# First attention of a two-layer gated Flamingo block: the keys' bias as a one-row product, key heads masked for both column blocks at once

## The chip, the cores and the metric

The kernel runs on one core of a Trainium2 chip. The metric is the device time of one execution in microseconds (us), the median of several runs. TensorE is written PE (its weight loads PEld), VectorE DVE, ScalarE ACT, GpSimd POOL and SyncE, which issues most transfers, SP.

## The reference

Two layers, each a gated cross attention and a gated feed-forward part over 16 sequences of 64 tokens with 256 features. Only the first attention is touched by the change; cut to that:

```python
x = x + tanh(g_xattn[0]) * L0_xattn(layernorm(x), ctx)     # then routed experts, second attention, second experts

def L0_xattn(x, cond, wq, bq, wkv, bkv, wp, bp):           # 16 heads of 16 features
    q = qdq(x) @ qdq(wq).T + bq                            # qdq: round to int8 steps per row
    kv = cond @ wkv.T + bkv
    k, v = split(kv, 2, axis=-1)
    attn = softmax(q_heads @ k_heads.T / sqrt(16))
    o = attn @ v_heads
    return qdq(o) @ qdq(wp).T + bp
```

## The kernel before

The 1024 tokens are eight tiles of 128 rows, worked on as four pairs of tiles (256 tokens, four sequences). Each engine has one program, written out by hand, and the engines are kept in step by semaphores: the class Stage counts, for each PSUM bank, how often it was filled (`filled`, `wait_full`) and emptied (`empty`, `wait_emptied`, `claim`). All work on an engine is in the order in which it is written.

The first attention is pipelined by pairs. A "front" turns one pair's tokens and context and makes queries, keys and values; `attend0` makes scores, softmax, output and projection of one pair. The head of the program is the front of pair 0 alone; then a loop of three iterations does `attend0` of pair i together with the front of pair i+1; a tail does the last pair without a front.

The order within one loop iteration, by engine:

- PE: scores of pair i (L1234; 8 products, 16 instructions), token and context transposes of pair i+1 (L1160), transposes of the first tile's probabilities, `queries` and `keys` of pair i+1 (L1167), transposes of the second tile's probabilities, transposes of the queries, the products of probabilities and values (L1259, 64 instructions), `values` of pair i+1 (L1167, 16 instructions), transposes of the quantised output (`ointT`), and the projection `y` (L1167).
- ACT: exponential of the first tile (L902), copies of the turned tokens and context, exponential of the second tile, four copies of turned probabilities (L852), the copy of the turned queries, then `key_heads` (L884), then the copy of `ointT`, on which `y` waits.
- DVE: bias and residual add of the pair before (L1768 to L1775), maximum and subtraction for each of four score banks (L1743, L1744), queries (L1711 to L1716), output divided by its sums (L1752, L1753), its quantisation (L1643 to L1653, the last of which releases the `ointT` transposes), values (L1725), then `y`.

`key_heads` turns the keys of a pair, which lie in PSUM bank 5 as two blocks m of 128 features (partitions) by 256 keys, into `kT_heads`: for each block m and each of its eight heads h a copy of the block in which only the 16 partitions of head h are not zero, so that one product of 64 query rows gives the scores of eight heads. The mask `headmask` is a factor for each partition. The keys' bias is added in the same activation, as `bk_heads`, which POOL makes once (L715) from the two columns `bk_col` and the mask. That is 16 activations of 128x256 for each pair.

`keys` is four products (two blocks m, two halves k of the features); a product of fp32 operands is two PE instructions in the trace. The small constants, among them the two transfers of `bk_col`, share one semaphore, `loaded["small"]`. ACT waits for it ahead of the gates' tanh (L868), and then for `bkheads_ready` ahead of everything else in the first attention, the first `copy_ctxT` included.

Of the kernel before, what the change touches and what calls it, by code (L numbers as in the profile page):

```python
# [11 lines left out]
ALU = mybir.AluOpType  # L12
ACT = mybir.ActivationFunctionType
X_AXIS = mybir.AxisListType.X

P = 128
# [2 lines left out]
QMAX = 127.0  # L19
QFLOOR = 1e-8  # L20
LOWEST = -3.0e38
N_SMALL = 11
N_CONSTS = 27
ATTN0_STEPS = 16
FACTORS_BY_PAIR = ((0, 1), (2, 3, 4, 5), (6, 7, 8, 9))
# [79 lines left out]
def flamingo_two_layers(nc, x, ctx_tokens, g_xattn, g_ffn, l0x, l0f, l1x, l1f, out):  # L105
    B, S, D = x.shape
    T = B * S
    NT = T // P
    KD = D // P
    H0 = 16  # L110
    DH = D // H0
    HB = P // DH
# [27 lines left out]
    with ExitStack() as stack:  # L140
        def sb(name, shape, dt=F32):
            return stack.enter_context(nc.sbuf_tensor(name, shape, dt))

        def sem(name):
            return stack.enter_context(nc.semaphore(name))

        psum = [stack.enter_context(nc.psum_tensor(f"bank{b}", [P, 512], F32)) for b in range(8)]
# [5 lines left out]
        ones = sb("ones", [P, P])  # L153
        ones_bf = sb("ones_bf", [P, P], BF16)
        before_bf = sb("before_bf", [P, P], BF16)
        headmask = sb("headmask", [P, HB])
# [16 lines left out]
        class Shared:  # L173
# [79 lines left out]
        wkv0T = proj.carve([P, KD, 2 * D])  # L253
# [9 lines left out]
        hot_row = proj.carve([P, K1 * NT, P], BF16)  # L263
        proj.at = after_rows
        ha = proj.carve([P, 2, 2 * R])
        bk_col = sb("bk_col", [P, KD])
        bk_heads = sb("bk_heads", [P, KD, HB])
        router = sb("router", [P, KD, E])
        conf_raw = sb("conf_raw", [E, D])
        confT = sb("confT", [P, KD, E])  # L270
# [17 lines left out]
        kT_heads = att.carve([P, KD, 4, HB * S]).rearrange("p m b (h s) -> p m b h s", h=HB)  # L288
# [54 lines left out]

        turned = Shared("turned", 8 * D)
        kT = turned.carve([P, KD, 2 * P])
        ctxT = turned.carve([P, KD, 4, 2, S])
        xnT = turned.carve([P, KD, 2 * P])
        turned.next_tenants()
# [51 lines left out]
        loaded = {n: sem(f"{n}_loaded") for n in (  # L400
            "wq0", "wkv0", "small", "wp0", "l1_weights", "ffn0", "base1", "late1", "factors1_gate", "factors1_up")}
# [5 lines left out]
        xint_ready, q_ready, kheads_ready, v_ready = (  # L407
            sem(n) for n in ("xint_ready", "q_ready", "kheads_ready", "v_ready"))
        probs_ready = sem("probs_ready")
        oint_ready, xn_ready, xn_stored = sem("oint_ready"), sem("xn_ready"), sem("xn_stored")  # L410
        ctx_copied, max_ready, bkheads_ready = sem("ctx_copied"), sem("max_ready"), sem("bkheads_ready")
        xn1_ready, nmax_ready, p1_ready = sem("xn1_ready"), sem("nmax_ready"), sem("p1_ready")
        best_ready, score_exp_ready, chosen_ready, sums_ready, slots_ready, bids_exp_ready, z_ready = (
            sem(n) for n in ("best_ready", "score_exp_ready", "chosen_ready", "sums_ready", "slots_ready", "bids_exp_ready",
# [31 lines left out]
        attn0_head = banks.stage(sum(front0, []))  # L446
# [80 lines left out]
        def bcast(vec, n):  # L527

            return vec.rearrange("(a n) -> a n", a=1).broadcast_to([P, n])

        @block.sync
        def _(sp):
# [6 lines left out]
            def load_ctx(i):  # L539
# [5 lines left out]
            small = [  # L545
                (gates_raw[:, 0, :], bcast(g_xattn, 2)), (gates_raw[:, 1, :], bcast(g_ffn, 2)),
                (bq_bc[:, :], bcast(l0x["bq"], D)), (bp_bc[:, :], bcast(l0x["bp"], D)),
                (bv_bc[:, :], bcast(l0x["bkv"][D:2 * D], D)),
                *((bk_col[:, m:m + 1], l0x["bkv"][m * P:(m + 1) * P].rearrange("(p a) -> p a", a=1)) for m in range(KD)),
                (router[:, :, :], l0f["router_w"].rearrange("(k p) e -> p k e", p=P)),  # L550
                (conf_raw[:, :], l1f["conf_W"]), (confb_bc[:, :], bcast(l1f["conf_b"], E)),
                (wealth_bc[:, :], bcast(l1f["expert_wealth"], E)),
            ]
# [82 lines left out]
            for pair in range(QUADS - 2):  # L636
                stage, i = of_pair(pair)
# [25 lines left out]
        def _(pool):  # L663
# [45 lines left out]
            def rstd_of(n):  # L709
# [1 line left out]
                pool.tensor_tensor(rstd[:, :], var_eps[:, :], minus_half[:, :], ALU.pow).then_inc(rstd_ready, 1)  # L711

            rstd_of(1)
            pool.wait_ge(loaded["small"], 16 * N_SMALL)
            pool.tensor_tensor(bk_heads[:, :, :], bk_col[:, :].rearrange("p (m a) -> p m a", a=1).broadcast_to([P, KD, HB]),  # L715
                               headmask[:, :].rearrange("p (a h) -> p a h", a=1).broadcast_to([P, KD, HB]), ALU.mult
                               ).then_inc(bkheads_ready, 1)
            rstd_of(2)

            def scatter(slots, n):  # L720
# [129 lines left out]
        def _(act):  # L850
# [18 lines left out]


            act.wait_ge(consts_ready, N_CONSTS)
            act.wait_ge(bkheads_ready, 1)

            def copy_ctxT(stage, i):
                stage.wait_full(act, "ctxT", i)
# [1 line left out]
                copy(ctxT[:, :, :, 0, :], src).then_inc(ctx_copied, 1)  # L877
                stage.empty(copy(ctxT[:, :, :, 1, :], src), "ctxT")

            def key_heads(stage, m, i):  # L880

                stage.wait_full(act, "kT", i)
                for h in range(HB):
                    ins = act.activation(kT_heads[:, m, :, h, :], psum[5][:, bass.ts(m, 2 * P)].rearrange("p (b s) -> p b s", b=4),  # L884
                                         ACT.Identity, bias=bk_heads[:, m, h:h + 1], scale=headmask[:, h:h + 1])
                    if m == KD - 1 and h == HB - 1:
                        stage.empty(ins, "kT")
                    else:
                        ins.then_inc(kheads_ready, 1)
# [14 lines left out]
            def attend0(stage, i, front):  # L904
                exps(stage, i, 0)
                if front:
                    copy_xintT(stage, i)
                    copy_ctxT(stage, i)
                exps(stage, i, 1)
                for s in range(2):  # L910
                    for m in range(2):
                        stage.wait_full(act, f"pT{s}{m}", i)
                        stage.empty(copy(probsT[:, s, bass.ts(m, 512)], psum[2 * s + m][:, :]), f"pT{s}{m}")
                if front:
                    copy_qT(stage, i)
                    for m in range(KD):
                        key_heads(stage, m, i)
                stage.wait_full(act, "ointT", i)
                stage.empty(copy(ointT[:, :, :, :], psum_bf[3][:, 0:512].rearrange("p (a k t) -> p a k t", a=2, k=KD)), "ointT")

            copy_ctxT(attn0_head, 0)
            for m in range(KD):
                key_heads(attn0_head, m, 0)
            copy_xintT(attn0_head, 0)
            copy_quantised("wpT", "sp", wp0T, sp_bc, (0, 1), 2)
            copy_qT(attn0_head, 0)
# [226 lines left out]
        def _(pe):  # L1153
# [36 lines left out]
            def context_T(stage, i, pair):  # L1190
                pe.wait_ge(ctx_loaded, pair * 16 + 16)
                transposes(stage, "ctxT", i, psum[6], [ctx_in[:, s, bass.ts(k, P)] for k in range(KD) for s in range(2)], ident)

            def keys(stage, i):
                stage.wait_emptied(pe, "ctxT", i)
                stage.claim(pe, "kT", i)
                for m in range(KD):
                    ins = product(psum[5][:, bass.ts(m, 2 * P)],
                                  [(wkv0T[:, k, bass.ts(m, P)], ctxT[:, k, :, 0, :]) for k in range(KD)])
                stage.filled(ins, "kT")  # L1200

            def values(stage, i):
# [23 lines left out]
            def attend0(stage, i, front, pair):  # L1226
                of_front(Stage.wait_emptied, pe, "qT", stage, attn0, i)
                of_front(Stage.wait_emptied, pe, "kT", stage, attn0, i)
                pe.wait_ge(kheads_ready, pair * (H0 - 1) + (H0 - 1))
                for s in range(2):  # L1230
                    for m in range(KD):
                        stage.claim(pe, f"s{s}{m}", i)
                        for b in range(2):
                            ins = pe.matmul(psum[2 * s + m][bass.ts(b, S), :], qT[:, m, bass.ds(s * P + b * S, S)],  # L1234
                                            kT_heads[:, m, 2 * s + b, :, :], start=True, stop=True)
# [37 lines left out]

            context_T(attn0_head, 0, 0)
            prologue.wait_emptied(pe, "wkvT1")
            keys(attn0_head, 0)
            values(attn0_head, 0)
            tokens_T(attn0_head, 0, 0)
# [859 lines left out]
```

## Time and profile before

| | us |
|---|---|
| median of 3 runs | 580.39 |
| lowest and highest | 576.41, 581.02 |
| the profiled execution's own time | 581.78 |
| its span, first to last instruction | 579.8 |

The mean granted clock of TensorE in the profiled execution was 0.890 of full speed. All times in rows are from the start of the span. The first attention fills about the first 123 us; the loop's three iterations start at about 34.5, 55.9 and 77.2 us (first score product), the tail at 98.7 us.

### The profile page before, as it was taken

To read this page: it belongs to the slowest core of one execution; us is meant where nothing else is said; L and a number is where in the kernel's file an instruction comes from. 1 tells how busy PE (TensorE), PEld (TensorE's weight loads), DVE (VectorE), ACT (ScalarE), POOL (GpSimd) and SP (SyncE) were. 2 spreads that over 40 slices of the span, in tenths; PEclk is the share of its full clock that TensorE was granted. 3 is DMA by queue.
4 is the path that set the end of the run, shared out by engine and by line. 5 is a ranking of instruction groups with operands and counts; after the bars stand their busy time and mean duration, and the time that the engine had idled before them with its cause. 6 is when DMAs were issued, how large, how long until landed. Compare 5 with 4: busy or idle time off the path is not lost.

```text
span 579.8 us, 9431 instructions
## 1 busy us (share of the span) xinstructions
PE 456.1 (79%) x2639; PEld 355.1 (61%) x2640; DVE 314.9 (54%) x711; ACT 251.1 (43%) x554; POOL 198.3 (34%) x193
## 2 busy tenths in 40 slices
PE   3588968637987889146886599967999999999980
PEld 2446746526544445035664488856888888888870
DVE  5875686475221222346566545716666666667750
ACT  2537756213222223213343127645566666666640
POOL 4100000010860000435000100027688888888732
PEclk9969999658898999658999659985999999999995
DMA  7990000013597221359920124455555555555513
GB/s 225 337 360 15 18 0 1 0 52 113 183 375 235 72 69 54 90 113 222 206 59 2 53 93 187 162 186 200 149 164 164 162 166 165 163 163 162 155 19 90
DMA packets 39526, 78.29 MB, mean 135 GB/s; under 512 B 4617, under 2 KB 31249, under 8 KB 39441
## 3 DMA queue, kind: packets, MB, share of 16 engines
q0 software_dynamic: 11840, 45.36, 28.1%
q1 hardware_dynamic: 27664, 32.67, 17.0%
q8 instruction: 11, 0.18, 0.1%
q14 instruction: 11, 0.08, 0.1%
HBM read 58.22 MB, written 20.84 MB: 136 GB/s over the span
## 4 chain that ended last, share of the span: by engine, by line
PE 63%; DVE 12%; ACT 9%; issue 7%; DMA 6%; POOL 1%; POOLq 0%; DVEq 0%; SPq 0%; ACTq 0%
PE bank L1167 16%; PE bank L1543 12%; PE bank L1160 12%; PE bank L1339 6%; ACT att L884 5%; PE bank L1534 4%; PE bank L1535 3%; DMA rings<-expert_inputs 3%; PE bank L1489 2%; PE bank L1491 2%; PE bank L1490 2%; DMA x_and_xn<-in_x 2%; DVE wB_parts L1926 1%; PE bank L1259 1%; PE bank L1234 1%
## 5 line engine op out<-in xcount | busy, mean ns | idle before, releaser
L711 POOL TENSOR_TENSOR rstd<-var_eps,minus_half 128x8 f32<-128x8 f32 x4 | 6.6, 1661 | 172.2 <-DVE var_eps L1688 172.2
L1339 PE MATMUL bank<-region,small_rings 128*128 (+1 forms) x96 | 52.4, 632 | 6.8 <-issue 5.7
L1160 PE MATMUL bank<-ident,rings 128*128 128x128 f32 x166 | 32.2, 300 | 29.9 <-issue 20.8
L802 POOL TENSOR_TENSOR early<-early 128x512 f32<-128x512 f32 (+1 forms) x46 | 52.0, 1154 | 7.8 <-ACT early L1076 7.2
L1543 PE MATMUL bank<-base_down_hi,hidT_hi 128*128 128x320 f32 x161 | 53.5, 333 | 1.2 <-DVE hidT_lo L2079 1.2
L2043 DVE TENSOR_TENSOR early<-bank,proj 128x512 f32<-128x512 f32 (+1 forms) x92 | 52.8, 616 | 2.3 <-PE bank L1535 1.8
L1160 PEld LDWEIGHTS bank<-ident,early 128*128 128x128 f32 x241 | 30.5, 153 | 32.1 <-issue 22.9
L1543 PE MATMUL bank<-base_down_lo,hidT_hi 128*128 128x320 f32 x161 | 49.7, 309 | 0.0
L1543 PE MATMUL bank<-base_down_hi,hidT_lo 128*128 128x320 f32 x161 | 49.7, 309 | 0.0
L1160 PE MATMUL bank<-ident,early 128*128 128x128 f32 x241 | 39.4, 297 | 11.9 <-POOL tile_expert L671 9.2
L794 POOL DMA_INDIRECT sum_rows<-yrow,add_ids x23 | 37.1, 1613 | 23.9 <-DVE yrow L2067 21.1
L1160 PEld LDWEIGHTS bank<-ident,rings 128*128 128x128 f32 x166 | 21.2, 153 | 34.2 <-issue 26.4
L783 POOL DMA_INDIRECT rings<-token_rows,gather_ids x23 | 23.2, 1008 | 55.2 <-DVE wB_parts L1926 48.6
L852 ACT ACTIVATE proj<-bank 128x512 f32<-128x512 f32 (+3 forms) x48 | 24.8, 534 | 34.5 <-PE bank L1160 22.6
L1534 PE MATMUL bank<-wB_parts,xaT_hi 128*128 x92 | 38.5, 418 | 1.2 <-DVE xaT_lo L2048 1.2
L852 ACT ACTIVATE hidT_hi<-bank 128x512 fp32r<-128x512 f32 (+1 forms) x46 | 24.8, 542 | 27.2 <-PE bank L1160 27.2
L1535 PE MATMUL bank<-wB_parts,xaT_lo 128*128 x92 | 35.0, 381 | 0.0
L956 ACT ACTIVATE early<-bank 128x256 f32<-128x256 f32 x24 | 9.2, 384 | 58.9 <-PE bank L1339 58.9
L2079 DVE TENSOR_TENSOR hidT_lo<-bank,hidT_hi 128x512 fp32r<-128x512 f32 (+1 forms) x46 | 28.5, 620 | 9.2 <-ACT hidT_hi L852 9.2
L1880 DVE COPY rings<-bank 128x256 f32<-128x256 f32 x24 | 10.2, 425 | 39.2 <-PE bank L1160 39.2
L1543 PEld LDWEIGHTS bank<-base_down_hi,hidT_hi 128*128 128x128 f32 x161 | 30.3, 188 | 1.7 <-issue 1.7
L884 ACT ACTIVATE att<-bank,bk_heads,headmask 128x256 f32<-128x256 f32 x64 | 29.7, 623 | 3.9 <-PE bank L1167 3.9
(277 smaller groups left out, 1105.2 us busy)
## 6 DMA issues: line engine op xcount, KB each, us to landing
base_rows<-proj SPq DMA_DIRECT2D x8, 896.0 KB, 3.6
region<-in_L_ffn_gate_B POOLq DMA_DIRECT2D x2, 1792.0 KB, 16.3
region<-in_L_ffn_up_B POOLq DMA_DIRECT2D x2, 1792.0 KB, 33.4
rings<-expert_inputs SPq DMA_DIRECT2D x24, 128.0 KB, 2.1
expert_outputs<-yrow SPq DMA_DIRECT2D x24, 128.0 KB, 1.7
expert_inputs<-yrow SPq DMA_DIRECT2D x2, 1024.0 KB, 8.0
region<-in_L_ffn_gate_w SPq DMA_DIRECT2D x2, 1024.0 KB, 8.9
region<-in_L_ffn_up_w SPq DMA_DIRECT2D x2, 1024.0 KB, 9.9
```

Source lines behind the costliest of these rows:

```text
L794: pool.indirect_dma_start(sum_rows, bass.IndirectOffsetOnAxis(ap=add_ids[:, t:t + 1], axis=0), yrow[:, t % 2, :], None, compute_op=ALU.add ...
L802: pool.tensor_tensor(hid[:, t % 2, lo:hi], act_g[:, t % 2, lo:hi], hid[:, t % 2, lo:hi], ALU.mult).then_inc(hid1_ready, 1)
L852: return act.activation(dst, src, ACT.Copy)
L884: ins = act.activation(kT_heads[:, m, :, h, :], psum[5][:, bass.ts(m, 2 * P)].rearrange("p (b s) -> p b s", b=4), ACT.Identity, bias=bk_he ...
L1160: ins = pe.transpose(out[0:blk.shape[1], at:at + rows], blk, idt[0:rows, 0:rows])
L1167: ins = pe.matmul(out, lhsT, rhs, start=(n == 0), stop=(n == len(pairs) - 1))
L1339: ins = pe.matmul(psum[bank][:, 0:2 * F0], xT[:, s, k, :], wgu0[:, bass.ds(e * (KD * 2 * F0) + k * 2 * F0, 2 * F0)], start=(k == 0), stop= ...
L1534: pe.matmul(out, xaT_hi[:, g % 2, a, :], wB1_r[:, cols], start=True, stop=False)
L1535: stage.filled(pe.matmul(out, xaT_lo[:, g % 2, a, :], wB1_r[:, cols], start=False, stop=True), f"{name}{half}_{g}")
L1543: ins = pe.matmul(psum[6][:, at:at + R + D], h[:, f, :], w[:, f, at:at + R + D], start=(f == 0 and w is down_hi and h is hidT_hi), stop=(f ...
L2043: stage.empty(tt(dst[:, g % 2, lo:hi], psum[2 * half + a][:, 0:hi - lo], gu_rows[:, g % 2, a, lo:hi], ALU.add), f"{name}{half}_{g}")
L2079: stage.empty(tt(hidT_lo[:, lo:hi, :], psum[4 + half][:, 0:(hi - lo) * P].rearrange("p (f t) -> p f t", f=hi - lo), hidT_hi[:, lo:hi, :].b ...
```

## The change

The keys' bias is loaded as one row, `bk_row`, into partition 0 of the tile `kT`, which the first attention doesn't use otherwise; one transfer of one row takes the place of two of a column each (`N_SMALL` 11 to 10). `keys` gets, for each block m, one more product with one row of contraction: the bias row as weights against a row of 256 ones. `key_heads` then has no bias, and covers both blocks m in one activation of 128x512, eight for each pair. POOL's `bk_heads` and ACT's wait for it are gone. PE waits for the small constants ahead of the first `keys`, and for the count of the key heads by the new number.

```diff
-        bk_col = sb("bk_col", [P, KD])
-        bk_heads = sb("bk_heads", [P, KD, HB])
+        bk_row = kT[0:1, 0, :]
@@ sync
-                *((bk_col[:, m:m + 1], l0x["bkv"][m * P:(m + 1) * P].rearrange("(p a) -> p a", a=1)) for m in range(KD)),
+                (bk_row, l0x["bkv"][0:D].rearrange("(a n) -> a n", a=1)),
@@ gpsimd, between rstd_of(1) and rstd_of(2)
-            pool.wait_ge(loaded["small"], 16 * N_SMALL)
-            pool.tensor_tensor(bk_heads[:, :, :], bk_col[:, :].rearrange("p (m a) -> p m a", a=1).broadcast_to([P, KD, HB]),
-                               headmask[:, :].rearrange("p (a h) -> p a h", a=1).broadcast_to([P, KD, HB]), ALU.mult
-                               ).then_inc(bkheads_ready, 1)
@@ scalar
-            act.wait_ge(bkheads_ready, 1)
-            def key_heads(stage, m, i):
+            def key_heads(stage, i):
                 stage.wait_full(act, "kT", i)
                 for h in range(HB):
-                    ins = act.activation(kT_heads[:, m, :, h, :], psum[5][:, bass.ts(m, 2 * P)].rearrange("p (b s) -> p b s", b=4),
-                                         ACT.Identity, bias=bk_heads[:, m, h:h + 1], scale=headmask[:, h:h + 1])
-                    if m == KD - 1 and h == HB - 1:
+                    ins = act.activation(kT_heads[:, :, :, h, :], psum[5][:, :].rearrange("p (m b s) -> p m b s", m=KD, b=4),
+                                         ACT.Identity, scale=headmask[:, h:h + 1])
+                    if h == HB - 1:
                         stage.empty(ins, "kT")
@@ tensor
+            ones_row = ones[0:1, :].rearrange("p (a t) -> p a t", a=1)
             def keys(stage, i):
                 stage.wait_emptied(pe, "ctxT", i)
                 stage.claim(pe, "kT", i)
                 for m in range(KD):
                     ins = product(psum[5][:, bass.ts(m, 2 * P)],
-                                  [(wkv0T[:, k, bass.ts(m, P)], ctxT[:, k, :, 0, :]) for k in range(KD)])
+                                  [(wkv0T[:, k, bass.ts(m, P)], ctxT[:, k, :, 0, :]) for k in range(KD)]
+                                  + [(bk_row[:, bass.ts(m, P)], ones_row.broadcast_to([1, 2, P]))])
                 stage.filled(ins, "kT")
@@ tensor, attend0
-                pe.wait_ge(kheads_ready, pair * (H0 - 1) + (H0 - 1))
+                pe.wait_ge(kheads_ready, pair * (HB - 1) + (HB - 1))
@@ tensor, head
             prologue.wait_emptied(pe, "wkvT1")
+            pe.wait_ge(loaded["small"], 16 * N_SMALL)
             keys(attn0_head, 0)
```

## Rows read from the trace of the kernel before

**Rows 1.** The page's chain that ended last, its shares by line.
```profile
PE bank L1167 16%; PE bank L1543 12%; PE bank L1160 12%; PE bank L1339 6%; ACT att L884 5%; PE bank L1534 4%; PE bank L1535 3%; DMA rings<-expert_inputs 3%; PE bank L1489 2%; PE bank L1491 2%; PE bank L1490 2%; DMA x_and_xn<-in_x 2%; DVE wB_parts L1926 1%; PE bank L1259 1%; PE bank L1234 1%
```

**Rows 2.** The chain in order of time, second iteration: start, us, what.
```profile
63.29 2.29 PE bank L1167 x12
...
67.63 6.55 ACT att L884 x15
74.69 0.72 ACT rings L852
```

**Rows 3.** Timeline of PE, second iteration: start, us, engine, line, operation.
```profile
63.13 0.60 PE L1167 MATMUL bank<-proj,rings 128*128 128x256 bf16 x4
63.59 1.99 PE L1167 MATMUL bank<-turned,proj 128*128 128x256 f32 x8
65.42 1.04 PE L1160 MATMUL bank<-ident,att 128*128 128x128 f32 x8
...
66.82 3.30 PE L1259 MATMUL bank<-att 128*64 128x34 f32 x64
70.05 3.72 PE L1167 MATMUL bank<-proj,turned 128*128 128x256 f32 x16
73.70 0.40 PE L1160 MATMUL bank<-ident_bf,rings 128*128 128x128 bf16 x4
```

**Rows 4.** Timeline of DVE, second iteration: the end of the output's quantisation.
```profile
73.22 0.43 DVE L1653 TENSOR_SCALAR rings<-rings 128x512 bf16<-128x512 f32 x1
```

**Rows 5.** Timeline of ACT in the second iteration, then PE and ACT in the tail.
```profile
62.45 1.08 ACT L852 ACTIVATE turned<-bank 128x512 f32<-128x512 f32 x2
...
67.50 7.42 ACT L884 ACTIVATE att<-bank,bk_heads,headmask 128x256 f32<-128x256 f32 x16
...
118.33 0.61 PE L1160 MATMUL bank<-ident_bf,rings 128*128 128x128 bf16 x4 [3.58 <-DVE rings L1653]
118.98 0.60 ACT L852 ACTIVATE rings<-bank 128x512 bf16<-128x512 bf16 x1 [9.37 <-PE bank L1160]
```

**Rows 6.** Groups by line and form, 14 to 122 us: busy us, mean ns.
```profile
L884 ACT ACTIVATE att<-bank,bk_heads,headmask 128x256 f32<-128x256 f32 x64 | 29.7, 623 | 3.9 <-PE bank L1167 3.9
...
L852 ACT ACTIVATE att<-bank 128x512 f32<-128x512 f32 x16 | 8.7, 589 | 1.6 <-PE bank L1160 1.6
...
L852 ACT ACTIVATE proj<-bank 128x256 f32<-128x256 f32 x1 | 0.4, 385 | 0.5 <-PE bank L1183 0.5
```

**Rows 7.** Timeline of the head, the front of pair 0.
```profile
14.15 0.21 ACT L868 ACTIVATE gates<-gates_raw 128x4 f32<-128x4 f32 x1 [1.16 <-DMA wealth_bc<-in_L_ffn_expert_wealth]
...
16.46 1.09 ACT L852 ACTIVATE turned<-bank 128x512 f32<-128x512 f32 x2 [2.11 <-POOL bk_heads L715]
...
17.69 3.75 PE L1167 MATMUL bank<-turned,proj 128*128 128x256 f32 x8 [4.09 <-ACT turned L852]
...
26.80 0.40 PE L1160 MATMUL bank<-ident_bf,rings 128*128 128x128 bf16 x4 [1.75 <-DVE rings L1707]
...
28.69 0.69 ACT L852 ACTIVATE rings<-bank 128x512 bf16<-128x512 bf16 x1
...
29.54 0.29 DVE L1663 TENSOR_SCALAR small_rings<-ident,wscale 128x128 f32<-128x128 f32 x1
...
30.67 0.48 DVE L1711 SCALAR_TENSOR_TENSOR rings<-bank,qscale,proj 128x256 f32<-128x256 f32 x1 [0.84 <-PE bank L1167]
...
34.48 5.72 PE L1234 MATMUL bank<-att,rings 128*64 128x512 f32 x16 [0.97 <-ACT rings L852]
```

**Rows 8.** Stretches: us, busy time by engine, granted TensorE clock, DMA share, GB/s.
```profile
36.50:38.50 2.00, 2.00 (x6) 0.48 (x4) 1.68 (x3) 0.00 (x0) 0.00 (x0) 0.50 1.09 386
38.50:40.20 1.70, 1.70 (x10) 0.36 (x7) 1.67 (x3) 0.55 (x1) 0.00 (x0) 0.95 1.09 386
...
107.00:109.00 2.00, 1.99 (x9) 1.66 (x10) 0.00 (x0) 1.53 (x3) 0.00 (x0) 0.50 0.00 0
```

**Rows 9.** Timeline of PE, the tail's products of probabilities and values.
```profile
108.91 5.84 PE L1259 MATMUL bank<-att 128*64 128x34 f32 x64
```

More of the change, by code:

```diff
@@ L21 @@
 LOWEST = -3.0e38
-N_SMALL = 11
+N_SMALL = 10
 N_CONSTS = 27
@@ L410, in flamingo_two_layers @@
         oint_ready, xn_ready, xn_stored = sem("oint_ready"), sem("xn_ready"), sem("xn_stored")
-        ctx_copied, max_ready, bkheads_ready = sem("ctx_copied"), sem("max_ready"), sem("bkheads_ready")
+        ctx_copied, max_ready = sem("ctx_copied"), sem("max_ready")
         xn1_ready, nmax_ready, p1_ready = sem("xn1_ready"), sem("nmax_ready"), sem("p1_ready")
@@ L915, in attend0 @@
                     copy_qT(stage, i)
-                    for m in range(KD):
-                        key_heads(stage, m, i)
+                    key_heads(stage, i)
                 stage.wait_full(act, "ointT", i)
@@ L921, in _ @@
             copy_ctxT(attn0_head, 0)
-            for m in range(KD):
-                key_heads(attn0_head, m, 0)
+            key_heads(attn0_head, 0)
             copy_xintT(attn0_head, 0)
```

## The prediction

> **What bounds the kernel now.** I read the shares of the chain that ended last first: the masked key heads on ACT (L884) stand there with 5% of the span, some 29 us in four pairs [rows 1]. That invites the thought that whatever ACT saves there the kernel saves. So I then read that chain in order of time for one iteration of the loop [rows 2]: it runs through PE's queries and keys, PE's and ACT's turning of probabilities, the key heads, and then one ACT copy, that of the turned quantised output (ointT), on which the projection waits. The third view is the timeline of the same iteration by engine, to see what else that copy waits for. On PE, queries, keys, transposes, the products with the values and the values of the next pair follow without a gap from 63.13 to 73.8 [rows 3]; DVE's quantisation of the output ends at 73.22 + 0.43 = 73.65 [rows 4], and PE turns it from 73.70 to 74.10 [rows 3]. The ACT copy starts at 74.69 [rows 2]. So two chains reach the copy almost together: the key heads end there about 0.6 us after PE's turned output is ready. The iteration is bound by PE first, then by PE and DVE beside ACT, and ACT is only just the later.
>
> **The change part by part, inside the loop (three iterations).**
>
> *The bias products, added.* Eight key instructions start at 63.59 and the next work on PE at 65.42: 1.83 / 8 = 0.229 us each [rows 3]. Two more fp32 products of the same 256 columns are four more instructions: 4 x 0.229 = +0.92. They lie in the gapless stretch of PE, ahead of the second tile's transposes, the products with the values and `values`; the DVE quantisation that follows from those products moves with them, and so does ointT. All of it is on the path. No row has a product of one row of contraction this wide. From below: the bf16 queries, which stream the same 256 columns, take (63.59 - 63.13) / 4 = 0.115 each [rows 3], so 4 x 0.115 = 0.46. Nothing can come out below that, since the columns still have to pass. From above: the first keys took 3.75 / 8 = 0.47 each [rows 7], so 1.88. I take 0.92, the nearest row in shape, type and place.
>
> The Trainium skill has a rule that speaks against the change here. Its page "TensorE: Matmul & The Clock Gate", section "Why this matters for your kernels", says that a single product with 32 rows of contraction takes as long as one with 128. No run here shows that. By it the one row saves nothing, the four instructions cost the 0.92 and the sum below stays; by the lower end the sum would be about 1.4 us lower (0.46 in each of three iterations).
>
> *The key heads, shortened.* Sixteen of them take from 67.50 to the copy at 74.69 [rows 2, 5]: 7.19 / 16 = 0.449 apart. Copies from PSUM last 589 ns for 512 elements and 385 for 256 [rows 6], 0.80 ns for an element, so 256 elements more cost 0.204. Two copies of 128x512 back to back take 1.08 [rows 5], so start 1.08 - 0.59 = 0.49 apart. The 0.449 of a key head less 0.204 is 0.245 that doesn't go by size; the same for the copy is 0.49 - 0.41 = 0.08. The difference, 0.165, I put down to the two operands read for each partition, mask and bias; one of them goes, 0.08. A new activation is then 0.49 + 0.08 = 0.57 from the next, eight take 4.6, and ACT saves about 2.6 a pair. Ends: 0.49 each if the mask costs nothing (saves 3.3); 0.653 if the whole fixed part stays (saves 2.0); 0.90 if the wide form costs twice the narrow one (saves nothing).
>
> *What of that counts.* The copy of ointT can't start before PE has turned the output. In the tail, where ACT waits for PE alone, it starts at 118.98, 0.04 after PE's end at 118.33 + 0.61, and takes 0.60 [rows 5]. In the iteration that would be done at 74.10 + 0.04 + 0.60 = 74.74 against 74.69 + 0.72 = 75.41 [rows 2]. So only 0.67 of the 2.6 is on the path; the rest is ACT waiting for PE. With the keys' 0.92 the key heads start at 68.4 and end at 73.0, the turned output is there at 75.0: ACT has 2.0 to spare and comes back on the path only if an activation takes over (75.0 - 68.4) / 8 = 0.82.
>
> An iteration: +0.92 - 0.67 = +0.25, three of them +0.75.
>
> **The head.** ACT's first context copy waited 2.11 for POOL's bk_heads [rows 7]; without it, it starts at 14.4, after the tanh, instead of 16.46. Keys then start about 15.6 instead of 17.69, and take 3.75 + 4 x 0.47 = 5.6, to 21.2 instead of 21.4: the bias products eat what the wait gave. Key heads run from 21.2 to 25.9 instead of 28.7. Then the copy of the turned tokens no longer follows them but PE's turning, done at 26.80 + 0.40 = 27.2, which waits for DVE [rows 7], and DVE is untouched; the copy starts 1.45 earlier than its 28.69. The next user but one is DVE with the queries at 30.67, which waited 0.84 for PE; but DVE was busy with the second weight until 29.54 + 0.29 = 29.83 [rows 7]. So 0.8 of the 1.45 arrives, and the first scores start near 33.7 instead of 34.48. They ran at a granted clock of 0.50, the 1.2 GHz level, which rose about 38.5, after products without a break since 34.48 [rows 7, 8]. If the rise comes as much earlier, the 0.8 is kept; if it comes at the same time, half of it is, as the work of the earlier start was done at half speed. I take -0.6. The new wait of PE for the small constants costs nothing: ACT waits for the same semaphore ahead of the tanh, and the keys need ACT's copies after it [rows 7]; behind it on PE only keys and values are queued. If this cover were gone it would cost PE the time until the last small transfer, which lands before 14.15. POOL's removed 0.2 us and one transfer issue less on SP's queue have no one waiting: the loads behind them are used later, by the layers after.
>
> **Sum.** +0.75 - 0.6 = +0.15 on the profiled execution's 581.78, that is 581.9. That execution is 1.4 above the median; against the median of 580.39 I expect 580.5. From the ends: bias products at 0.46 and head at -0.8 give 3 x (0.46 - 0.67) - 0.8 = -1.4, so 579.0; bias products at 1.3, between full and half clock, and head at -0.4 give +1.5, so 581.9. For the forecast alone I keep 578.5 to 582.5.
>
> **The rivals.**
>
> *The wide activation costs as much as two narrow ones, slower.* Place: key heads on ACT in the loop; it decides from 0.82 us each. Then ACT is again the later at ointT, the 0.67 is not gained and each iteration pays the whole 0.92: 3 x 0.92 = +2.8, less 0.2 in the head, 583.0. For it: the narrow form is 0.245 dearer than its size explains, for a reason that I only put down to the operands. Against it: 512-element copies of the same ACT cost 1.5 times those of 256, not twice [rows 6]. Chance 0.08.
>
> *The chain's word is taken: the whole saving counts.* Four times 2.6 less three times 0.92 gives -7.6, so 572.8. Against it stand DVE's end at 73.65 and PE's at 74.10 [rows 3, 4]. Chance 0.03.
>
> *The clock falls elsewhere.* In the tail TensorE was granted 0.50 [rows 8] and the products with the values took 5.84 [rows 9], against 3.30 in the iteration [rows 3]. The change shifts every gap of PE: ahead of the projection it gets 0.67 shorter, and the dense part 0.92 longer. If the tail is spared, 2.5 less: 578.0, chance 0.14. If one iteration's products with the values fall to the 1.2 GHz level instead, 2.5 more: 583.0, chance 0.09. The trace can't say which; the three runs before lie 4.6 apart.
>
> *The one-row product is cheap.* At 0.46 instead of 0.92 the forecast becomes 579.2; inside its range. Chance 0.08.
>
> **How the numbers follow.** The forecast has the remaining chance, 0.58. Its range with the cheap product holds 0.66; taking in both clock cases and the dear activation, and 1 us for the uncertainty of a median of runs that spread over 4.6, 577.0 to 584.0 holds at least 8 in 10. A measurement here can tell about 1% from no change, 5.8 us: below 574.6 is the chain's case (0.03) and a spared clock with a low draw (0.03); above 586.2 is dear activation and fallen clock together, 0.05. The rest, 0.89, is within 1%.
>
> **What the profile after would show.** Key heads x32 of 128x512 at about 0.57 apart, eight in 4.6, and behind them ACT idle about 2 us until PE's turned output: right; no idle there: the dear activation. Twelve key instructions in the loop over about 2.75 instead of 1.83: right; 2.3: the cheap product. The distance from one iteration's projection to the next about 0.25 longer than before. The first scores near 33.7, ACT's first context copy near 14.4 with no wait for POOL. What would make the forecast wrong: ACT not waiting at ointT, PE's gap ahead of the second tile's transposes hiding the bias products, or a granted clock that differs over several stretches after the first attention.

## The result and the profile after

| | before | after |
|---|---|---|
| median, us | 580.14 (4 runs, 576.41 to 581.02) | 591.17 (4 runs, 590.41 to 593.1) |
| ratio, 95% interval | | 1.0177 [1.0140, 1.0214] |
| the profiled execution's own time | 581.78 | 591.77 |
| its span and clock | 579.8, 0.890 | 589.8, 0.891 |

The kernel became 11 us slower; 580.5 was forecast, with a range of 577.0 to 584.0. The mean clock is the same. Runs of the kernel before lie mostly near 580.5 or near 585.5, and the ratios, here and below, are those on record, formed from fast runs, so that a ratio and the quotient of two medians differ by up to 0.34%.

First, where the 10.1 us between the two profiled executions lie. Two marks cut the span: DVE's start of the normalisation behind the first attention, and GpSimd's first gather (POOL, an indirect transfer) of the first experts' outputs.

| | before | after | difference |
|---|---|---|---|
| up to the normalisation | 126.58 | 128.44 | +1.86 |
| from there to the first gather (router, first experts) | 110.86 | 116.41 | +5.55 |
| from there to the end | 342.3 | 345.0 | +2.7 |

So the part that the diff edits gives the smallest share, and more than half comes between the marks, where no edited line runs. The last row is no fixed part of the change: in a second profile of the same kernel (e8 below) it is 342.9, 0.6 above before.

**The attention.** PE's timeline after, the head first, then the second iteration, answers to [rows 3, 7].

```profile
16.35 2.05 PE L1159 MATMUL bank<-turned,proj 128*128 128x256 f32 x4 [2.85 <-ACT turned L847]
18.32 1.22 PE L1159 MATMUL bank<-ones,turned 1*128 1x256 f32 x2
19.47 2.08 PE L1159 MATMUL bank<-turned,proj 128*128 128x256 f32 x4
...
63.13 0.60 PE L1159 MATMUL bank<-proj,rings 128*128 128x256 bf16 x4
63.59 1.13 PE L1159 MATMUL bank<-turned,proj 128*128 128x256 f32 x4
64.66 0.69 PE L1159 MATMUL bank<-ones,turned 1*128 1x256 f32 x2
65.28 1.13 PE L1159 MATMUL bank<-turned,proj 128*128 128x256 f32 x4
66.34 0.69 PE L1159 MATMUL bank<-ones,turned 1*128 1x256 f32 x2
66.97 1.09 PE L1152 MATMUL bank<-ident,att 128*128 128x128 f32 x8
68.42 3.30 PE L1254 MATMUL bank<-att 128*64 128x34 f32 x64
```

From the first key product to the transposes it is 66.97 - 63.59 = 3.38 us, where it was 1.83: +1.55 an iteration. A one-row product takes 0.62 from its start to the next start, where two instructions with 128 rows would take 0.46, and the four full ones ahead of it take 1.07 instead of 0.92: the change of shape costs on both sides, 0.775 for each product in all. The weight loads (PEld) show where it goes, here after and then e11 below, which has a product of all 128 rows in the same place:

```profile
64.65 0.29 PEld L1159 LDWEIGHTS bank<-ones,turned 1*128 1x128 f32 x2 [0.33 <-issue]
65.28 0.73 PEld L1159 LDWEIGHTS bank<-turned,proj 128*128 128x128 f32 x4 [0.33 <-issue]
```

```profile
63.55 0.41 PEld L1161 LDWEIGHTS bank<-ident,turned 128*128 128x128 f32 x2
63.98 0.84 PEld L1161 LDWEIGHTS bank<-turned,proj 128*128 128x128 f32 x4
```

With equal shapes the weights of the next product load 0.22 us ahead of it, under the product before (63.55 and 63.77, 63.98 and 64.20). At each change of shape PEld is idle for 0.33 us, and the load starts with its product (64.65 and 64.66, 65.28 and 65.28).

ACT's timeline after, in the same two stretches, answers to [rows 5, 7], and DVE's last quantisation to [rows 4].

```profile
15.02 0.21 ACT L863 ACTIVATE gates<-gates_raw 128x4 f32<-128x4 f32 x1 [2.13 <-DMA wealth_bc<-in_L_ffn_expert_wealth]
15.13 1.07 ACT L847 ACTIVATE turned<-bank 128x512 f32<-128x512 f32 x2
22.73 4.74 ACT L878 ACTIVATE att<-bank,headmask 128x512 f32<-128x512 f32 x8 [6.53 <-PE bank L1159]
...
69.11 4.75 ACT L878 ACTIVATE att<-bank,headmask 128x512 f32<-128x512 f32 x8
75.74 0.60 ACT L847 ACTIVATE rings<-bank 128x512 bf16<-128x512 bf16 x1 [1.89 <-PE bank L1152]
```

```profile
74.82 0.43 DVE L1649 TENSOR_SCALAR rings<-rings 128x512 bf16<-128x512 f32 x1
```

Eight key heads take 4.75, and then ACT waits 1.89 us for PE's turned output: the saving on ACT is there, and not on the path. The chain after answers to [rows 1, 2] and says the same: the key heads have left its shares by line, and in the iteration PE alone stands ahead of the copy.

```profile
PE bank L1159 20%; PE bank L1152 12%; PE bank L1539 12%; PE bank L1335 6%; PE bank L1530 4%; DMA rings<-expert_inputs 4%; PE bank L1531 3%; PE bank L1254 3%; PE bank L1485 2%; PE bank L1486 2%; PE bank L1487 2%; DVE wB_parts L1922 1%; DMA wealth_bc<-in_L_ffn_expert_wealth 1%; PE bank L1229 1%; DVE smax L1739 1%
```

The same chain in order of time, second iteration:

```profile
63.30 3.74 PE bank L1159 x16
67.03 1.46 PE bank L1152 x12
68.49 3.23 PE bank L1254 x64
71.72 3.65 PE bank L1159 x16
75.38 0.34 PE bank L1152 x4
75.74 0.61 ACT rings L847
```

By DVE's first maximum of each, the three iterations are 1.11, 0.92 and 0.92 longer, and the first begins 1.10 earlier (35.39 instead of 36.49); that is the +1.86.

**Behind the attention.** The first experts' rows come to SBUF over SP's queue, and beside them POOL's queue loads the weights of the second layer into base_down and into the tile att, which the first attention has left. Both kernels issue the same transfers. The view of DMA issues, 150 to 195 us, gives queue, count, KB each and the median time to landing; first before, then after.

```profile
att<-in_L_ffn_down_A POOLq DMA_DIRECT2D x7, 256.0 KB, 9.8
rings<-expert_inputs SPq DMA_DIRECT2D x12, 128.0 KB, 3.9
...
att<-in_L_ffn_down_B POOLq DMA_DIRECT2D x2, 512.0 KB, 13.0
```

```profile
att<-in_L_ffn_down_A POOLq DMA_DIRECT2D x7, 256.0 KB, 13.7
rings<-expert_inputs SPq DMA_DIRECT2D x11, 128.0 KB, 5.7
...
att<-in_L_ffn_down_B POOLq DMA_DIRECT2D x2, 512.0 KB, 18.8
```

The same weights take 40 to 45% longer to land, and the rows of the first experts wait with them. The windows (start and end, us, busy time of PE, PEld, DVE, ACT, POOL, granted clock, DMA share, GB/s), before and then after, show that the DMA engines are just as busy (1.06 and 1.05) but move 253 GB/s instead of 354.

```profile
170.00:175.00 5.00, 4.28 (x17) 2.50 (x16) 1.27 (x3) 1.85 (x6) 0.00 (x0) 1.00 1.06 354
```

```profile
175.00:180.00 5.00, 3.18 (x11) 1.67 (x11) 0.85 (x2) 1.04 (x3) 0.00 (x0) 1.00 1.05 253
```

The chain in order of time has two waits of the first experts for their rows, before and then after: together 4.5 us longer.

```profile
156.63 7.32 DMA rings<-expert_inputs
...
172.31 9.16 DMA rings<-expert_inputs
```

```profile
166.81 9.27 DMA rings<-expert_inputs
...
176.75 11.68 DMA rings<-expert_inputs
```

From the issue of base_gate, the first of these loads, to the landing of the last down_B it is 26.6 us before and 32.3 after. I call this the load stretch.

### The profile page after: what moved, and what is told of

It is laid out like the page before. It is cut to its first block, busy times and chain, and to the rows that moved or that the text cites. A ratio compares the mean times of both kernels' runs of the same rounds, so it can differ in the third digit from the quotient of the medians.

```text
span 589.8 us, 9429 instructions
## 1 busy us (share of the span) xinstructions
PE 468.7 (79%) x2655; PEld 361.7 (61%) x2656; DVE 315.5 (53%) x711; ACT 241.0 (41%) x522; POOL 197.5 (33%) x192
## 4 chain that ended last, share of the span: by engine, by line
PE 69%; DVE 11%; issue 7%; DMA 6%; ACT 3%; SPq 1%; POOL 1%; POOLq 0%; DVEq 0%; ACTq 0%
PE bank L1159 20%; PE bank L1152 12%; PE bank L1539 12%; PE bank L1335 6%; PE bank L1530 4%; DMA rings<-expert_inputs 4%; PE bank L1531 3%; PE bank L1254 3%; PE bank L1485 2%; PE bank L1486 2%; PE bank L1487 2%; DVE wB_parts L1922 1%; DMA wealth_bc<-in_L_ffn_expert_wealth 1%; PE bank L1229 1%; DVE smax L1739 1%
## 5 line engine op out<-in xcount | busy, mean ns | idle before, releaser
L1152 PEld LDWEIGHTS bank<-ident,rings 128*128 128x128 f32 x166 | 20.5, 150 | 38.1 <-issue 27.5
L847 ACT ACTIVATE hidT_hi<-bank 128x512 fp32r<-128x512 f32 (+1 forms) x46 | 24.8, 541 | 27.2 <-PE bank L1152 27.2
L1159 PE MATMUL bank<-turned,proj 128*128 128x256 f32 x96 | 30.0, 466 | 2.9 <-ACT turned L847 2.9
```

The source lines that it names most:

```text
L847: return act.activation(dst, src, ACT.Copy)
L1152: ins = pe.transpose(out[0:blk.shape[1], at:at + rows], blk, idt[0:rows, 0:rows])
L1159: ins = pe.matmul(out, lhsT, rhs, start=(n == 0), stop=(n == len(pairs) - 1))
```

## The experiments

Ahead of the first four runs I had two theories. The first (theory A): the one-row products make the attention late, and the delay grows behind it, as the router's PE work falls into a lower granted clock: in the window 130 to 135 us, the clock (third number from the end) is 0.84 before and 0.50 after. The rival: the attention's delay is what it is, and the rest comes from elsewhere. The windows, before and then after:

```profile
130.00:135.00 5.00, 5.00 (x41) 5.00 (x41) 0.89 (x5) 1.20 (x2) 0.00 (x0) 0.84 0.34 108
```

```profile
130.00:135.00 5.00, 5.00 (x26) 5.00 (x25) 1.28 (x5) 2.25 (x4) 0.00 (x0) 0.50 0.64 213
```

All runs in one table: start of the normalisation, time from there to the first gather, load stretch (all of the profiled execution), median, and the ratio to the kernel before on the same chip. "Old" means that the tile att lies where it lay before, "moved" that it lies where it does after, 96 bytes lower.

| run | att | norm. | to gather | loads | median | ratio [95%] |
|---|---|---|---|---|---|---|
| before | old | 126.58 | 110.9 | 26.6 | 580.14 | |
| after | moved | 128.44 | 116.4 | 32.3 | 591.17 | 1.0177 [1.0140, 1.0214] |
| e1_no_bias | moved | 121.03 | 115.3 | 32.3 | 583.96 | 1.0032 [0.9992, 1.0072] |
| e2_full_rows | moved | 127.77 | 115.5 | 32.8 | 587.93 | 1.0115 [1.0046, 1.0183] |
| e3_row_added | old | 130.45 | 110.6 | 27.6 | 586.64 | 1.0103 [1.0040, 1.0166] |
| e4_delay | old | 126.17 | 111.1 | 27.7 | 585.20 | 1.0064 [1.0029, 1.0099] |
| e5_after_padded | old | 129.06 | 111.0 | 27.5 | 586.39 | 1.0053 [1.0021, 1.0086] |
| e6_before_moved | moved | 124.61 | 115.5 | 32.8 | 585.00 | 1.0058 [1.0023, 1.0094] |
| e7_no_bias_padded | old | 120.78 | 113.2 | 27.2 | 579.41 | 0.9931 [0.9893, 0.9969] |
| e8_after_again | moved | 127.49 | 117.4 | 33.1 | 590.79 | 1.0130 [1.0085, 1.0174] |
| e9_no_bias_pad32 | 64 below | 122.61 | 114.6 | 32.1 | 582.36 | 1.0031 [0.9993, 1.0068] |
| e10_att_back | old | 126.07 | 110.9 | 27.1 | 583.74 | 1.0028 [0.9998, 1.0058] |
| e11_full_rows_padded | old | 126.23 | 110.0 | 27.3 | 581.76 | 0.9998 [0.9957, 1.0040] |
| e12_no_bias_pad352 | 256 above | 122.65 | 111.6 | 27.1 | 579.51 | 0.9936 [0.9903, 0.9969] |

The medians of before, on the chip of each group of runs, were 581.86 (e1 to e4), 582.31 (e5 to e8) and 581.26 (e9 to e12).

**e1_no_bias.** The kernel after without the keys' bias; what is left out adds the same number to all scores of a query and head, so the softmax gives the same.

```diff
-                (bk_row, l0x["bkv"][0:D].rearrange("(a n) -> a n", a=1)),
...
-                                  + [(bk_row[:, bass.ts(m, P)], ones_row.broadcast_to([1, 2, P]))])
```

> The changed kernel without the keys' bias: no row loaded, no one-row products; the wide masked activations stay. (The bias is left out; it adds the same number to all scores of a query and head.) Theory A: in the changed kernel the one-row products cost 0.775 each on TensorE's chain (1.55 an iteration, not 0.92), the wide activations are no loss, and whatever comes late at the end of the first attention then meets a lower granted clock and crowded row loads. Then each loop iteration is 0.6 to 0.7 shorter than before, the router's normalisation starts near 124 instead of 126.6 (before) and 128.4 (changed), and the time is 572 to 580. Rival B: the wide activations or the head's new order do the harm: still above 585.

The attention did what it should: the second iteration takes 20.68, by DVE's first maxima, against 21.35 before, and the normalisation starts 5.6 earlier than before; 2.95 of that is a tail that ran at a higher granted clock (23.21 us from its first maximum to the normalisation, 26.16 before). But the time is 583.96, not below 580: of the 5.6 us 4.4 are lost again before the first gather, where no one-row product is left to blame. This miss sent me to the transfers.

**e2_full_rows.** The kernel after with the bias spread over all 128 rows, against the identity: a product of the same size, in the full shape.

```diff
-        bk_row = kT[0:1, 0, :]
+        bk_row = kT[:, 0, :]
-                (bk_row, l0x["bkv"][0:D].rearrange("(a n) -> a n", a=1)),
+                (bk_row, bcast(l0x["bkv"][0:D], D)),
...
-                                  + [(bk_row[:, bass.ts(m, P)], ones_row.broadcast_to([1, 2, P]))])
+                                  + [(bk_row[:, bass.ts(m, P)], ident_rows.broadcast_to([P, 2, P]))])
```

> The changed kernel with the bias added by a product of all 128 rows instead of one: the bias is loaded into all partitions, and the product is against the identity. Theory A: the dearness of the one-row product is the change of shape of the array, so full rows take 0.23 an instruction, 0.92 an iteration; the router's normalisation starts near 126.5, about as before, and the time is 577 to 584. Rival C: any bias product costs 0.7 to 0.8 here, whatever its rows; the normalisation then starts near 128.4 and the time is 588 to 593.

Keys take 41.30 to 44.00 = 2.70 in the first iteration: +0.87, or 0.43 a product. The full shape costs what was forecast, the one row nearly twice that. The rest missed what theory A expected: the normalisation starts at 127.77, as the second iteration met a granted clock of 0.50 (62 to 64 us) and took 1.73 longer than before, where the first and the third took 0.18 and 0.19; and the time is 587.93, just under the 588 of the rival, with a load stretch as long as after.

**e3_row_added.** The kernel before with two one-row products of zeros in `keys`, all else as it was.

```diff
+                                  + [(yrow[0:1, 0, bass.ts(m, P)], ones_row.broadcast_to([1, 2, P]))])
```

> The kernel before, with the two one-row products added to the keys (weights of zeros, so that the output stays) and nothing else of the change. Theory A: 1.55 an iteration and about 3 in the head, as the first key heads are on the path there: the router's normalisation starts near 134, and the time is 588 or more. Rival: were the one-row products hidden beside other work, the normalisation would stay within 1 of 126.6 and the time within 582.

Keys take 67.08 to 70.45 = 3.37, as in the kernel after. The normalisation starts 3.9 later than before, less than I had expected, as the tail ran mostly at the full clock (23.09 us instead of 26.16), and the time stays below the 588 expected; yet from there to the first gather it is 110.6, as before.

**e4_delay.** The kernel before with four idle steps on DVE, 1.85 us, ahead of the normalisation.

```diff
+            for _ in range(4):
+                step.then(ts(rounded[:, :, :], rounded[:, :, :], 1.0, None, ALU.mult))
             row_stats((NT - 2, NT - 1))
```

> The kernel before, with VectorE held up 1.85 between the first attention's last residual and the router's statistics (four idle multiplications by 1); nothing of the change. Theory A: a late end of the first attention is enough to lose the rest: the router stage runs at the lower granted clock (3 more) and the expert rows' loads collide (2 to 3 more), time 587 to 592. Rival B: the 8 us after the attention belong to the change itself: time 582.

It cost 0.64% [0.29, 0.99], between the two expectations and so no verdict by itself. From the normalisation to the gather there is nothing extra: 111.1. But the profiled execution tells little of a delay: its tail ran at a higher clock, and the normalisation started at 126.17, no later than before.

The first theory falls by e3: the slow router is there (21.15 us from the start of the normalisation to the first scatter, as after; 17.96 before), but the time to the gather isn't longer. What the router loses is given back, since the first experts wait for their rows in any case: their second wait ends 54.9 us behind the start of the normalisation before, and 55.3 in e3. The kernel after itself (e8) has the other half: its profile has the router at the clock of before, 17.74 us to the first scatter, and still 117.4 to the gather, 4.2 us of the excess in the same two waits for rows. Its window from 130 us:

```profile
130.00:135.00 5.00, 5.00 (x41) 5.00 (x40) 0.69 (x4) 1.82 (x4) 0.00 (x0) 0.84 0.48 158
```

Over all runs of the table the router's pace doesn't sort the times to the gather, and the place of att does: 110.0 to 113.2 with att in its old place or 256 bytes above it, 114.6 to 117.4 with att moved or 64 below, each with fast and with slow routers among them. What e1, e2 and the kernel after share, and e3 and e4 don't, is the load stretch, and behind it the addresses. Tiles are laid out in SBUF in the order in which they are made. The change drops bk_col and bk_heads, 96 bytes per partition with their padding, and so every later tile lies 96 bytes lower: att at 142240 instead of 142336. Before, region, base_down, att and rings begin at multiples of 256 bytes, after, 160 past one. gate_A, up_A and down_A are loaded into att in rows of 256 bytes (64 fp32 numbers), down_B in rows of 1024.

**e5_after_padded.** The kernel after with the two tiles back, unused. Its theory for this and the next: the addresses make the loads slow.

```diff
+        sb("bk_col", [P, KD])
+        sb("bk_heads", [P, KD, HB])
         router = sb("router", [P, KD, E])
```

> The changed kernel with two unused tiles in the places of the two that it dropped, so that every tile behind them in SBUF has its address of before again. Theory D (addresses): dropping 96 bytes moved the weights' tiles off a multiple of 256 bytes, and loads in short rows into them run at 250 instead of 350 GB/s while the first experts' row loads wait behind them; with the old addresses 5 to 7 of the 10 us come back, the time is 1 to 5 above before, and the load stretch behind the scatter runs at 340 to 400 GB/s. Rival A (a late attention and the granted clock alone): the time stays 8 to 11 above before.

**e6_before_moved.** The kernel before with the two tiles made last. Not one instruction differs, only addresses.

```diff
-        bk_col = sb("bk_col", [P, KD])
-        bk_heads = sb("bk_heads", [P, KD, HB])
         ...
         yrow = sb("yrow", [P, 2, D])
+        bk_col = sb("bk_col", [P, KD])
+        bk_heads = sb("bk_heads", [P, KD, HB])
```

> The kernel before with its two small tiles for the keys' bias placed last in SBUF, so that the tiles behind their old place move by the same 96 bytes as in the changed kernel; not one instruction differs. Theory D: 4 to 7 slower than before, the load stretch behind the scatter at 250 GB/s. Rival A: no difference, within 1.

**e7_no_bias_padded.** e1 with the two tiles of e5.

> The changed kernel without the keys' bias (left out; it adds the same number to all scores of a query and head) and with the old addresses. Theory D: its attention is about 2.9 shorter than before and nothing later is slower: 576 to 580, 2 to 4 below before and 4 to 7 below the same kernel at the moved addresses. Rival A: within 1 of the kernel at the moved addresses, so 0 to 2 above before.

**e8_after_again.** The kernel after, unchanged, on the chip of e5 to e7.

> The changed kernel itself, on the same chip as the three others, for comparison with them: 1.5 to 2 per cent above before by either theory.

DMA issues of e5, then of e6:

```profile
att<-in_L_ffn_down_A POOLq DMA_DIRECT2D x7, 256.0 KB, 10.1
...
att<-in_L_ffn_down_B POOLq DMA_DIRECT2D x2, 512.0 KB, 14.0
```

```profile
att<-in_L_ffn_down_A POOLq DMA_DIRECT2D x7, 256.0 KB, 13.7
...
att<-in_L_ffn_down_B POOLq DMA_DIRECT2D x2, 512.0 KB, 19.1
```

The kernel after with the old addresses loads as the kernel before does; the kernel before with the new addresses loads as the kernel after. The DMA packets in the traces say which loads suffer. A packet of 4 KB of gate_A, up_A and down_A took 188 ns (median) before and in e5, e10 and e12, and 242 to 265 after and in e6 and e9. One of base_down, whose rows are 1024 bytes, took 159 to 167 in all seven, though base_down too lay 96 bytes lower in after, e6 and e10. In the windows e5 moves 350 GB/s and e6 252, then:

```profile
175.00:180.00 5.00, 3.37 (x13) 1.67 (x11) 1.27 (x3) 1.04 (x3) 0.00 (x0) 1.00 1.05 350
```

```profile
170.00:175.00 5.00, 3.58 (x14) 1.81 (x12) 0.96 (x3) 1.04 (x3) 0.00 (x0) 1.00 1.06 252
```

In time the addresses cost 590.79 - 586.39 = 4.4 us in the changed kernel (e8, e5; I had expected 5 to 7), and 0.58% [0.23, 0.94], 3.4 us, in the kernel before (e6; by the medians 2.7; I had expected 4 to 7: right in sign, smaller in size). Without a bias, on one chip, e9 and e12 lie 2.9 us apart by the medians and 5.5 by the ratios; e1 and e7, on two chips, 5.9 by the ratios. e7 met its expected time, but not the expectation that nothing later is slower: with the slow router it took 113.2 to the gather, 2.4 above before, and why stays open. e8 came out 1.30% above before, a little under the 1.5 to 2 expected. What is left with the old addresses is the products: e5 is 0.53%, 3.1 us, above before (4.1 by the medians). All that the bias as rows costs is e5 - e7 = 7.0; three iterations of 1.55 are 4.65 of it.

The last four runs asked which multiple counts, which tile, and what is left once both causes are out.

**e9_no_bias_pad32 and e12_no_bias_pad352.** e1 with a spare tile of 32 bytes, which puts att at a multiple of 64 bytes and 192 past one of 256, and with one of 352 bytes, at the next multiple of 256 above the old place.

```diff
+        sb("spare", [P, 8])     # e12: [P, 88]
         router = sb("router", [P, KD, E])
```

> The changed kernel without the keys' bias (left out; it adds the same number to all scores of a query and head), with an unused tile of 32 bytes, so that the weights' tiles start 64 bytes below a multiple of 256. If a multiple of 64 is enough, the load stretch behind the scatter lasts 27 and the time is 3 to 4 below before; if only a multiple of 256 is, the stretch lasts 32 to 33 and the time is 0 to 2 above before.

> The changed kernel without the keys' bias (left out, as above), the weights' tiles 256 bytes above their place of before, again on a multiple of 256. If the multiple counts, the load stretch lasts 27 and the time is 3 to 4 below before; if the very addresses of before mattered, 32 and 0 to 2 above.

DMA issues of e9, then of e12:

```profile
att<-in_L_ffn_down_A POOLq DMA_DIRECT2D x7, 256.0 KB, 13.5
...
att<-in_L_ffn_down_B POOLq DMA_DIRECT2D x2, 512.0 KB, 18.6
```

```profile
att<-in_L_ffn_down_A POOLq DMA_DIRECT2D x7, 256.0 KB, 10.0
...
att<-in_L_ffn_down_B POOLq DMA_DIRECT2D x2, 512.0 KB, 13.1
```

A multiple of 64 isn't enough (load stretch 32.1); another multiple of 256 is as good as the old place (27.1). A multiple of 128 alone was not run.

**e10_att_back.** e6 with 96 bytes put in ahead of att: region and base_down stay moved, att and all behind it lie in the old place.

```diff
+        sb("spare", [P, 24])
         att = Shared("att", max(attn_words, late_words))
```

> The kernel before with its two small tiles placed last, and 96 unused bytes ahead of the tile att: the second layer's weights that land in att (short rows of 256 bytes, and others) have their address of before, region and base_down stay 96 bytes lower. If it is the loads into att that suffer, the load stretch behind the scatter is back at 27 and the time within 1 of before; if it is those into region or base_down, 32 and 3 above before.

Down_A lands in 9.9 again, the load stretch is 27.1, and the time 0.28% [-0.02, 0.58] above before: 1.6 us, or 2.5 by the medians, where I had expected at most 1, and not clear of no change. So region and base_down aren't the tiles that matter for the loads. This run puts att and the tiles behind it back together; that it is att I take from the loads, which go there, and from their packets.

**e11_full_rows_padded.** e2 with the two unused tiles: the change as forecast, that is, with bias products at the forecast's price and without the shift.

> The changed kernel with the bias as a product of all 128 rows (0.23 an instruction measured, against 0.39 for the row) and with the old addresses: the two things that the forecast missed are taken out. Then an iteration is 0.2 longer than before, the load stretch lasts 27, and the time is within 2 of before, as forecast. If a bias product on TensorE has a further price, it is 3 or more above before.

Its time is 0.9998 [0.9957, 1.0040] of before: the +0.15 of the forecast can't be told from it. PE's timeline of e11 in the second iteration has keys from 62.80 to 65.49, 2.69 us where 2.75 was forecast:

```profile
62.80 1.13 PE L1161 MATMUL bank<-turned,proj 128*128 128x256 f32 x4
63.77 0.59 PE L1161 MATMUL bank<-ident,turned 128*128 128x256 f32 x2
64.20 1.03 PE L1161 MATMUL bank<-turned,proj 128*128 128x256 f32 x4
65.06 0.59 PE L1161 MATMUL bank<-ident,turned 128*128 128x256 f32 x2
65.49 1.04 PE L1154 MATMUL bank<-ident,att 128*128 128x128 f32 x8
```

The fastest versions are e7 and e12, 0.6 to 0.7% below before: no bias on the keys at all, which the softmax doesn't see, with att at a multiple of 256.

## Why the prediction was wrong

- **The step that failed most is "POOL's removed 0.2 us and one transfer issue less on SP's queue have no one waiting".** It treats the removal of bk_heads as the removal of its instructions. The removal of its tile was never costed, and no rival held it. The 96 bytes of the two dropped tiles moved att off a multiple of 256: 4.4 us (e8 less e5) of the 8.5 by which the changed kernel lay above before on that chip.
- **The bias products were mis-sized.** I took 0.92 an iteration from full-shape rows; 1.55 was measured. The upper end of 1.88 held it, but for the range I cut that end to 1.3 without a row. With the old addresses the excess is 3.1 us [1.2, 5.0] by the ratio of e5. The loop shows 3 x (1.55 - 0.67) = 2.6 of it, and the head gave 1.1 back in after; the rest is within the interval. The Trainium skill's page "TensorE: Matmul & The Clock Gate", section "Why this matters for your kernels", makes a single product with 32 rows of contraction as long as one with 128. The runs show it otherwise for one row between neighbours with 128 rows: 0.775 with one row, 0.43 to 0.44 with 128; the measurement decides.
- **The key heads were right:** 0.575 apart, (4.75 - 0.72) / 7, where 0.57 was forecast, and an idle ACT of 1.89 us behind them, where 2.0 was.
- **What of that counts was right:** of 2.6 saved on ACT, 0.67 was to be on the path. Without bias (e7) the second iteration takes 20.67, against 21.35 before: 0.68.
- **The head gained a little more than forecast, with its steps off and in part by luck.** ACT's first copy started at 15.13, not 14.4, since the tanh waited for a transfer until 15.02; a one-row product took 1.15 there (18.32 to 19.47), where 0.94 was forecast, and the key heads began at 22.73, not 21.2. Scores start at 33.97 (33.7 forecast), and the first maximum comes 1.10 earlier, where -0.6 to -0.8 was forecast. Only 0.51 of that is the earlier scores. The rest is the granted clock: it was 0.50 from 30 us on before, and 1.00 until 34 after, where PE was busy without a break from 16.35 to 29.1.
- **The rivals:** the dear activation and the chain's word are refuted by ACT's 1.89 idle, and the cheap product by the 0.775. The tail was not spared the low clock: 26.2 us from its first maximum to the normalisation in both profiles. The clock did fall elsewhere: the router at 0.50 in the profile after, though not in e8, the same kernel. It cost nothing up to the first gather in e3 and e5; in e7 the 2.4 stay open.
- **Open:** the 2.7 us from the first gather to the end. They are 2.1 in e5, with the old addresses, 0.1 in e6, with the new, and 0.6 in e8, the same kernel, so they go neither with the addresses nor with the change. And 2.3 of the 7.0 between e5 and e7. It isn't in the head, where the first maximum of e5 comes 0.5 earlier than that of e7; in the two profiled executions the tail is 3.1 longer in e5, at a lower granted clock, but whether that holds for the medians isn't shown.

## What to carry to other kernels

A tile that is dropped moves all tiles that are made after it. Before a change that adds or drops small tiles is timed, compare the start addresses of the tiles that transfers in short rows write (256 bytes here; base_down's rows of 1024 showed no loss), and keep those at multiples of 256 bytes, by the order in which tiles are made or by padding; to attribute a time, run the kernel before with the new addresses and the new one with the old. A product with one row of contraction among full ones should be counted at more than a full one, and a term that cancels, as a bias on the keys does in the softmax, is better left out than moved.

## What the runs showed of the hardware

- Loads from DRAM to SBUF in rows of 256 bytes: 350 to 354 GB/s in the windows in which they go into a tile at a multiple of 256 bytes, 252 to 253 at 160 past one, with the DMA engines equally busy (1.05 and 1.06), and 188 against 242 to 265 ns for a packet of 4 KB; at a multiple of 64 alone, as slow (load stretch 32.1 instead of 27). The Trainium skill's page "DMA: Bandwidth & Descriptors", section "How a descriptor splits into AXI transactions", says of reads that the first transaction of a descriptor which doesn't start at a 256-byte boundary starts at the boundary below, and that the bytes ahead of the start are fetched unused and still cost. No run here moves the address that is read; the runs show a cost of misalignment on the side that is written.
- An fp32 product with one row of contraction between products with 128 rows: 0.775 us against 0.44 for 256 columns, part of it (0.15) in the full products ahead of it. At each change between the two shapes the next weights load with their product, and not 0.22 us ahead of it.
- In e3 the router took 3.2 us longer to the first scatter than before, at the lower granted clock, and the time from the normalisation to the first gather stayed at 110.6: the waits for rows behind it took that up. The slower loads, beside which the first experts' rows waited longer, were not taken up: in after 5.55 us went through to the gather.
